# ScalarE's norm pieces (ReLU and spread of the own bias) moved in front of the step's exponential

**Profiler page.** The page is one execution under the profiler, slowest core; times in us unless marked ns, Lnnn a source line. Parts: engine busy times, 40 slices in busy tenths (PEclk is TensorE's granted clock), DMA queues, the critical chain, the costliest instruction groups (busy, mean ns, idle before and its releaser), DMA issues.

```text
span 1341.8 us, 34033 instructions
## 1 busy us (share of the span) xinstructions
PE 1247.8 (93%) x11846; PEld 856.3 (64%) x11846; DVE 1154.9 (86%) x2700; ACT 1136.5 (85%) x2227; POOL 899.4 (67%) x1337
## 2 busy tenths in 40 slices
PE   3689998999999999999999999899999999899898
PEld 2456755677656775577755776567765777557555
DVE  6599999888898989889898888988899898887884
ACT  5499888988898888988889888898889888898792
POOL 6656667766687666866677766876668666684562
PEclk8799999999999999999999999999999999999999
DMA  8586647566675665668666675676656667842332
GB/s 260 150 178 141 158 116 146 127 145 159 123 150 132 152 145 133 131 134 162 142 131 134 131 163 127 141 127 154 150 128 141 142 147 149 166 96 68 95 68 56
DMA packets 467082, 184.54 MB, mean 138 GB/s; under 512 B 361568, under 2 KB 456160, under 8 KB 466912
## 3 DMA queue, kind: packets, MB, share of 16 engines
q1 hardware_dynamic: 466336, 181.31, 61.3%
q10 hardware_dynamic: 576, 1.05, 0.4%
HBM read 64.82 MB, written 33.55 MB: 73 GB/s over the span
## 4 chain that ended last, share of the span: by engine, by line
PE 61%; issue 10%; ACT 10%; DVE 8%; POOL 6%; DMA 3%; SPq 1%; DVEq 0%; ACTq 0%; POOLq 0%
PE t_ps L780 16%; PE s_ps L769 11%; PE o_ps L802 9%; PE side_ps L955 7%; PE side_ps L858 4%; ACT probs L1023 3%; PE o_ps L808 3%; PE side_ps L917 3%; PE side_ps L889 2%; ACT probs_t L1031 2%; POOL probs L1425 2%; DVE probs L1248 2%; ACT h L1049 2%; DVE probs L1230 1%; PE o_ps L817 1%
## 5 line engine op out<-in xcount | busy, mean ns | idle before, releaser
L1230 DVE CUSTOM_DVE_ANT_0 probs<-s_ps,mask_add 128x1024 f32<-128x1024 f32 x504 | 615.2, 1221 | 126.4 <-PE s_ps L769 121.1
L1023 ACT ACTIVATE probs<-probs,neg_max 128x1024 f32<-128x1024 f32 x504 | 583.1, 1157 | 94.6 <-DVE neg_max L1230 93.3
L1425 POOL TENSOR_TENSOR probs<-probs 128x256 f16<-128x256 f32 x504 | 349.0, 693 | 336.9 <-DVE probs L1248 336.2
L780 PEld LDWEIGHTS t_ps<-ident,probs 128*128 128x128 f32 x3024 | 352.4, 141 | 176.5 <-issue 77.6
L780 PE MATMUL t_ps<-ident,probs 128*128 128x128 f32 x3024 | 425.0, 275 | 41.1 <-ACT probs_t L1031 33.8
L1031 ACT COPY probs_t<-t_ps 128x512 f32<-128x512 f32 x512 | 298.0, 582 | 47.7 <-PE t_ps L780 41.7
L769 PE MATMUL s_ps<-k_op,q_op 128*128 128x512 f16 x1024 | 308.1, 383 | 12.7 <-DMA k_op<-qk_next 9.2
L1239 DVE COPY probs_t<-t_ps 128x256 f32<-128x256 f32 x512 | 211.2, 413 | 2.4 <-PE t_ps L780 2.0
L802 PE MATMUL o_ps<-probs_t,v_op 128*32 128x256 f32 x3072 | 205.1, 385 | 4.3 <-DVE o L1261 4.1
L1248 DVE CAST probs<-probs 128x256 f16<-128x256 f32 x504 | 186.3, 370 | 1.6 <-ACT probs L1023 1.3
L769 PEld LDWEIGHTS s_ps<-k_op,q_op 128*128 128x128 f16 x1024 | 86.8, 98 | 100.7 <-DVE neg_max L1230 44.1
(11 more groups left out here) (106 smaller groups left out, 1405.0 us busy)
## 6 DMA issues: line engine op xcount, KB each, us to landing
x_in<-in_x SPq DMA_DIRECT2D x62, 256.0 KB, 3.0
probs_t<-probs SPq DMA_TRANSPOSE x512, 2.5
qk_other<-qk SPq DMA_DIRECT2D x32, 256.0 KB, 2.5
out<-base SPq DMA_DIRECT2D x32, 256.0 KB, 2.4
v_next<-m SPq DMA_DIRECT2D x24, 256.0 KB, 2.4
v_op<-v_next SPq DMA_DIRECT2D x16, 384.0 KB, 3.7
qk_next<-qk SPq DMA_DIRECT2D x24, 256.0 KB, 2.6
q_op<-qk_next SPq DMA_DIRECT2D x20, 256.0 KB, 3.6
```

Of the source, the lines that this page charges most:

```text
L780: mm = pe.transpose(t_ps[:, half, P * j:P * j + P], probs_of(u)[:, P * k:P * k + P], ident32[:, :])
L1023: nc.scalar.activation(at, at, ACT.Exp, bias=neg_max[:, u:u + 1], scale=-1.0, accum_out=row_sum[:, u:u + 1]).then_inc(r.sems["exp"], 1)
L1230: nc.vector.tensor_tensor_reduce(out=probs_of(u), in0=s_ps[:, u % 2, :], in1=mask_add[:, 2 * qb + qt, :], scale=-1.0, scalar=3e38, op0=ALU ...
L1425: nc.gpsimd.tensor_tensor(probs16[:, u % 4, 1, :], probs_of(u)[:, KT * P:N], probs16[:, u % 4, 0, :], ALU.subtract).then_inc(r.sems["plo"], 1)
```

**Old kernel.**

| | before |
|---|---|
| median of three runs | 1346.94 us |
| the profiled execution's own time | 1343.61 us |
| span of that profile | 1341.8 us |
| TensorE busy | 1247.8 us (93%) |
| VectorE busy | 1154.9 us (86%) |
| ScalarE busy | 1136.5 us (85%) |
| GpSimd busy | 899.4 us (67%) |
| exponential (L1023), 504 in probs | 583.1 us, 1157 ns each; idle before 94.6 us, of which 93.3 us until VectorE's row bound |
| ReLU (L1049), 64 + 60 + 4 | 37.8 + 35.7 + 2.2 us |
| spread of the own bias (L1129), 64 | 32.8 us, 512 ns each |
| ScalarE's copy out of PSUM (L1031), 512 | 298.0 us, 582 ns each; idle before 47.7 us |

**Task.**

```python
# x [8, 1024, 256], adj [1024, 1024]
h = jnp.maximum(_layernorm(x), 0.0)
q, k, v = (split_heads(h @ W.T + b) for W, b in ((Wq, bq), (Wk, bk), (Wv, bv)))   # 8 heads of 32
scores = jnp.einsum('bhqd,bhkd->bhqk', q, k) / np.sqrt(32)
scores = jnp.where((adj == 0)[None, None], -jnp.inf, scores)
out = jnp.einsum('bhqk,bhkd->bhqd', softmax(scores), v)
x = x + merge_heads(out) @ Wo.T + bo

h = jnp.maximum(_layernorm(x), 0.0)
mi, mj = h @ Wi.T, h @ Wj.T
deg = adj.sum(axis=1)
x = x + deg[None, :, None] * (mi + b) + jnp.einsum('ij,bjo->bio', adj, mj)
```

**Change tried.** In a round that has units of its own, ScalarE now does the spread of the own bias and the ReLUs of a step behind the copies out of PSUM and in front of the exponential. They stood behind the exponential and behind the copies of the side pieces. The two loops are moved into a function of their own with nothing altered in them; in SETUP and REST they keep their place. The waits of each piece are the same, and so is everything on the other engines.

```diff
@@ -1152,6 +1152,8 @@
                 if r.plan.own:
                     for i in r.plan.piece_at(s, "a"):
                         copy_sums(r, i)
+
+            def norms(r, s):
                 for t in range(2):
                     for order, job in r.plan.norms_at(s, t):
                         if job[0] == "tail":
@@ -1167,10 +1169,13 @@
                     for k in r.plan.blocks_at(s, 1):
                         copy_inverse(r, k)
                     if r.plan.own:
+                        norms(r, s)
                         exponentials(r, s)
                     if r is SETUP and s in WEIGHTS_HI:
                         weight_hi(WEIGHTS_HI.index(s))
                     side(r, s)
+                    if not r.plan.own:
+                        norms(r, s)
                     if r is SETUP and s in ADJ:
                         adj_float(ADJ.index(s))
                     if r is SETUP and s == FRONT_ALONE[3][1] + 4:
```

**Outcome.** Change in run time: +0.97%.

| | before | after |
|---|---|---|
| median | 1347.2 us (4 runs) | 1361.13 us (4 runs, 1360.33 to 1361.85) |
| ratio, 95% interval | | 1.0097 [1.0075, 1.0119] |
| the profiled execution's own time | 1343.61 us | 1361.84 us |
| span of that profile | 1341.8 us | 1360.1 us |

What follows compares the result with a forecast made beforehand. TensorE was taken to set the pace, busy 148.6 of 154 us mid-kernel. About 3 us gained from filled ScalarE waits, less 0 to 1 us for late exponentials, gave 1344 us, range 1337 to 1352 us.

Steps and rivals of the forecast that it cites:

- that a moved piece costs its own length: In a norm's step, a ReLU, a spread or both, 0.5 to 0.6 us, go in front of the exponential; no work removed.
- a piece fills the wait for VectorE's row bound: Where ScalarE waits before the exponential: four waits a batch, 1.44 us together, some 11 us of ScalarE time over eight batches.
- a quarter to a third of the filled waits would be passed on: Of some 11 us of ScalarE time, about 3 us gained; the rest off the path, TensorE being the fuller engine.
- a late exponential by itself is absorbed: In crowded steps the exponential ends 0.5 to 1.1 us later; its readers mostly have time to spare; 0 to 1 us lost.
- The strongest way to the other side: VectorE's cast waits 0.15 us in most of ten crowded norm steps a batch: 12 us lost against 3 gained, 1356 us.
- The chance of 0.18 for slower: Whole kernel: chance of slower by over 0.5%; against 0.22 for faster by over 0.5% and 0.60 for within 0.5%.

**Why the prediction was wrong.**

The forecast was 1344 us, range 1337 to 1352 us. The kernel took 1361.13 us against 1347.2 us before, ratio 1.0097 [1.0075, 1.0119].

**Main cause.** A batch's loop has 64 steps with one exponential each. Some of the moved pieces wait for GpSimd, and ScalarE works in program order, so their waits now hold up the exponential behind them. In five of the six middle batches the spread of the own bias ahead of the exponential of step 12 waits 1.63 to 1.65 us (1.26 in the sixth) for GpSimd to finish adding the last one from the same buffer, and the ReLU ahead of that of step 7 waits 0.88 us for GpSimd to finish with the buffer of the last norm. Two further spreads, at steps 18 and 58, wait about 0.3 us each. A kernel in the old order with only these waits repeated in front of the exponential took 1362.23 us (ratio 1.0119), so the waits alone make the whole loss. The full change with two buffers for the spread, so that it needs no such wait, took 1346.6 us (ratio 0.9997 [0.9984, 1.0011]), although the ReLU's 0.88 us were still there. So most of the loss needs the spread's wait. With only the ReLUs in front it was 1351.08 us (ratio 1.0033 [1.0020, 1.0047]).

**The failing step: that a moved piece costs its own length.** The prediction priced each piece at 0.5 to 0.6 us in front of the exponential and did not ask when the piece's own waits end. In the trace of before these waits left almost no mark, 1.1 us for all spreads, because each spread stood behind an exponential of 1.16 us, during which GpSimd worked. That is slack used by the old order, and a total over waits cannot show it. It had to be read by setting GpSimd's addition beside the place where the spread was to go: in the middle batch the addition ended at 547.59, and the exponential ahead of which the spread was put had started at 546.23, 1.36 us earlier. For the ReLU of step 7, GpSimd ended its work on the buffer at 532.79, and ScalarE had been done with the copy that now stands ahead of the ReLU at 532.02. These prices, about 1.3 and 0.8 us a batch, stood in the trace of before; measured were 1.63 and 0.88.

**Right: a piece fills the wait for VectorE's row bound.** The wait fell from 93.3 to 81.0 us, and at step 4 a ReLU of 0.60 us now sits in a gap that was 0.69 us. The reading under it was short, though: the prediction counted four such waits in the middle batch, 1.44 us, and the trace of before shows eight of at least 0.2 us, in steps with a ReLU or a spread, 2.73 us together. The four that it left out:

```profile
543.33 1.15 ACT L1023 ACTIVATE probs<-probs,neg_max 128x1024 f32<-128x1024 f32 x1 [0.54 <-DVE neg_max L1230]
...
648.33 1.15 ACT L1023 ACTIVATE probs<-probs,neg_max 128x1024 f32<-128x1024 f32 x1 [0.25 <-DVE neg_max L1230]
...
651.16 1.15 ACT L1023 ACTIVATE probs<-probs,neg_max 128x1024 f32<-128x1024 f32 x1 [0.25 <-DVE neg_max L1230]
...
661.25 1.15 ACT L1023 ACTIVATE probs<-probs,neg_max 128x1024 f32<-128x1024 f32 x1 [0.25 <-DVE neg_max L1230]
```

That the total still fell by about the forecast 11 us is luck in part, as the wait also grew in other steps (from 0.79 to 1.00 us at step 35).

**Wrong: that a quarter to a third of the filled waits would be passed on, 3 us.** With all but the two kinds of waiting pieces in front of the exponential, the time was 1347.52 us, ratio 1.0006 [0.9996, 1.0017]. Where a ReLU let ScalarE run ahead, another wait took its place: steps 25 to 28 came to 10.55 us before and 10.61 us after, since ScalarE, early at step 28, then waited 0.40 us for TensorE's neighbour sums. In the middle stretch TensorE was busy for 148.6 of 154 us, which fits a pace that is not ScalarE's to set.

**Right: a late exponential by itself is absorbed.** The prediction set 0 to 1 us for exponentials that start late behind 0.5 to 1.1 us of other work in crowded steps. With both spread and ReLUs in front and the spread's wait gone, the time was that of before. The readers did wait more there (the transposes' weight loads 43.1 us for exponentials against 13.3, VectorE's cast 6.6 against 1.3), but the time did not show it.

**The strongest way to the other side** was named as VectorE's cast waiting for late exponentials in some ten crowded steps a batch, 0.15 us each, 1356 us. The cast did wait (20.6 us in 41 places, 1.3 us before), and time was lost, but not from crowding: a wait came on top that made the exponential over 2 us late at step 12, beyond the cast's slack, and the cast there lost 1.28 us. The chance of 0.18 for slower was too low for a change that puts semaphore waits on GpSimd ahead of the longest ScalarE instruction of each step.

The Trainium skill, "TensorE: Matmul & The Clock Gate", section "Step-by-step: what each phase is for", says that TensorE is the only engine that reorders its instructions, and that only for its weight loads. The trace agrees for ScalarE: with the row bound there at about 552.07, the exponential still stayed behind the waiting spread until 554.11.

The Trainium skill, "Perfetto Trace Analysis", section "Per-instruction lifecycle: what the profiler-reported window actually captures", says that a semaphore wait lies outside an instruction's reported window. The trace agrees: the spread took 0.51 us both in the kernel before, without a wait, and in the one after, behind 1.63 us. Its duration told nothing of what it would hold up.

**What to carry to other kernels.**

Before moving a piece ahead on an engine that works in order, list the semaphores it waits on and read, from the trace of before, when each of them is reached, against the time at which the piece would now stand. In this kernel pieces without a late wait could be moved at no measurable cost; a piece with a late wait carries it to everything behind it on its engine. To part a piece's work from its waits, repeat only the waits in the new place and leave the work in the old; a second buffer for what is overwritten is the test from the other side.

**What the runs showed that was not expected.**

Putting 0.5 to 1.1 us of work in front of the exponential in a third of the steps changed nothing measurable (ratios 0.9997 and 1.0006), while waits of 1.63 and 0.88 us in 2 of 64 steps, with two of about 0.3 us, cost 1%.

Whether a delay lasts depends on what comes behind it. The changed kernel lagged behind the old one, counted from a batch's start, by 2.22 us at step 20 and 2.30 us at the batch's end, although ScalarE waits for VectorE's row bound again and again in between. With the spread's wait gone, the delay of 1.1 us at step 7 was made up by step 20 in five of six batches. With the spreads behind the exponential, about 0.9 us of the same delay stayed. The runs do not show why.

A small delay can also cost more than itself: in one batch of the kernel with two buffers for the spread, TensorE waited 2.03 us for a DMA, its granted clock was 0.63 in the 4 us around its end, so part of them ran at the lower level of 1.2 GHz, and the batch ended 2.9 us behind. It is one place in one execution, and nothing shows that the changed order caused it.
